# A graph layer on one core: the products of W1 and W2 ahead of weighted chunks 16 to 31, and the leaky step on ScalarE

**Profiler page.** One profiled execution on the slowest core, in us unless ns is written; L12 is line 12 of the kernel. 1 busy time (PEld: TensorE's weight loads), 2 busy tenths in 40 slices (PEclk: granted clock), 3 DMA queues, 4 the chain that ended last, 5 costly groups with the idle time before them and its releaser, 6 DMA issues.

```text
span 88.3 us, 1181 instructions
## 1 busy us (share of the span) xinstructions
PE 81.3 (92%) x398; PEld 65.3 (74%) x398; DVE 66.5 (75%) x114; ACT 47.0 (53%) x90; POOL 9.8 (11%) x20
## 2 busy tenths in 40 slices
PE   5999999999999950999999999999999999999970
PEld 3779777866888720888888888888888888888960
DVE  2899998988968999999439234384189399696990
ACT  5195997969797999028990055190247230220000
POOL 7000631710145020000000003000000000000000
PEclk9999999999999999999999999999999999999999
DMA  0984269999999907899000570000840000000024
GB/s 15 254 281 185 85 191 398 407 402 380 384 414 419 351 28 259 282 273 366 15 0 0 181 294 0 0 0 14 288 173 7 0 0 0 0 0 0 0 94 144
DMA packets 6805, 14.54 MB, mean 165 GB/s; under 512 B 784, under 2 KB 1040, under 8 KB 6800
## 3 DMA queue, kind: packets, MB, share of 16 engines
q1 hardware_dynamic: 5152, 9.23, 32.3%
q0 software_dynamic: 1648, 5.24, 17.4%
HBM read 9.75 MB, written 0.52 MB: 116 GB/s over the span
## 4 chain that ended last, share of the span: by engine, by line
PE 84%; DVE 10%; issue 2%; DVEq 1%
PE bank L705 37%; PE bank L746 15%; PE bank L821 13%; PE bank L657 10%; PE bank L669 3%; PE bank L760 3%; DVE w_lo L435 2%; DVE wdst_r L422 2%; PE bank L730 2%; PE bank L675 1%; DVE t_hi L519 1%; DVE t L519 1%; DVE t_lo L529 1%; DVE act_out L625 1%; DVE res L642 1%
## 5 line engine op out<-in xcount | busy, mean ns | idle before, releaser
L746 PE MATMUL bank<-wdst_r,src_r 128*128 128x512 f32 x64 | 15.6, 393 | 3.2 <-DVE wdst_r L422 3.2
L435 DVE TENSOR_TENSOR w_lo<-raw,w_hi 128x1024 fp32r<-128x1024 f32 x14 | 16.5, 1219 | 2.6 <-ACT w_hi L293 2.6
L746 PEld LDWEIGHTS bank<-wdst_r,src_r 128*128 128x128 f32 x64 | 11.9, 188 | 6.0 <-issue 3.6
L301 ACT ACTIVATE wdst_r<-onehot,ew_hi 128x256 fp32r<-128x256 bf16 x32 | 13.9, 500 | 0.0
L705 PE MATMUL bank<-w_hi,t_hi 128*128 128x512 f32 x52 | 13.4, 396 | 0.0
L705 PE MATMUL bank<-w_hi,t_lo 128*128 128x512 f32 x52 | 13.1, 393 | 0.0
L705 PEld LDWEIGHTS bank<-w_hi,t_lo 128*128 128x128 f32 x52 | 9.7, 188 | 2.1
L705 PE MATMUL bank<-w_lo,t_hi 128*128 128x512 f32 x44 | 11.2, 395 | 0.0
L705 PEld LDWEIGHTS bank<-w_hi,t_hi 128*128 128x128 f32 x52 | 9.5, 188 | 2.2 <-issue 0.3
L293 ACT ACTIVATE w_hi<-raw 128x1024 fp32r<-128x1024 f32 x10 | 10.0, 1052 | 0.9 <-DMA raw<-wt 0.9
L406 DVE TENSOR_TENSOR onehot<-iota,ed 128x512 bf16<-128x512 bf16 (+1 forms) x14 | 9.7, 760 | 0.0
(11 more groups left out here) (110 smaller groups left out, 107.6 us busy)
## 6 DMA issues: line engine op xcount, KB each, us to landing
raw<-wt SPq DMA_DIRECT2D x6, 1024.0 KB, 5.3
src_r<-onehot POOLq DMA_DIRECT2D x2, 1024.0 KB, 11.0
src_r<-onehot POOLq DMA_DIRECT2D x4, 512.0 KB, 5.2
raw<-w SPq DMA_DIRECT2D x2, 512.0 KB, 5.7
w_hi<-wt POOLq DMA_DIRECT2D x1, 1024.0 KB, 9.4
x_sb<-x SPq DMA_DIRECT2D x2, 256.0 KB, 3.0
row_bias<-rows SPq DMA_DIRECT2D x1, 512.0 KB, 12.1
row_bias<-rows SPq DMA_DIRECT2D x1, 256.0 KB, 2.6
```

The source lines that it names most:

```text
L301: nc.scalar.activation(wdst_r[:, c, part], onehot[:, c // QUAD, 1, c % QUAD], ACT.Copy, scale=scale[:, c:c + 1]).then_inc(made, 1)
L435: nc.vector.tensor_tensor(w_lo[slot][:, part], raw[:, s % RAW, part], w_hi[slot][:, part].bitcast(F32), ALU.subtract).then_inc(wlo_made, 1)
L746: mm = nc.tensor.matmul(aw_ps[m][:], src_r[:, c % SRC_RING, m * P:(m + 1) * P], wdst_r[:, c].rearrange("p t n -> p (t n)"), start=c == 0, ...
```

**Timings so far.**

| what | value |
|---|---|
| time, median of 3 runs | 90.62 us (90.14 to 91.82) |
| time of the profiled execution | 90.14 us |
| span of the profiled execution | 88.3 us |
| PE busy | 81.3 us (92%) |
| DVE busy | 66.5 us (75%) |
| ACT busy | 47.0 us (53%) |
| share of PE in the chain that ended last | 84% |
| share of DVE in that chain | 10% |
| ACT_TABLE_LOAD, one at the start of the program | 1.28 us |
| granted PE clock, all slices | 9 (90% or more) |

**Computes.**

```python
def prop(h):                       # norm_w = -dinv[row] * edge_weight * dinv[col]
    return segment_sum(norm_w[:, None] * h[row], col, num_segments=n)
Tx0 = xn                           # xn: layer norm of relu(layer norm of x), (256, 512)
out = Tx0 @ cheb_W[0].T
Tx1 = prop(Tx0)
out = out + Tx1 @ cheb_W[1].T
for k in range(2, 5):
    Tx2 = 2.0 * prop(Tx1) - Tx0
    out = out + Tx2 @ cheb_W[k].T
    Tx0, Tx1 = Tx1, Tx2
out = out + cheb_b
x_graph = where(out >= 0, out, 0.01 * out)
return xn @ lin_W.T + lin_b + x_graph
```

**Patch.** PE takes chunks 14 and 15 alone after W1's first product, then all that is left of W1 and all of W2, and then chunks 16 to 31 in one run. Before, chunks 14 to 17 stood after W1's first product, and chunks 18 to 31 after W2. DVE makes W2's low half ahead of the low halves of chunks 16 to 19; before it was the other way round. The leaky step moves from DVE, where it was one multiply and maximum, to ACT as a Prelu activation at the end of ACT's list.

```diff
@@ scalar
                     nc.scalar.activation(b_hi[i % 2][:, h], b32[k][:, h], ACT.Copy,
                                          scale=B_SCALE[k]).then_inc(bhi_made, 1)
 
+            for h in range(NH):
+                act.wait_ge(g_made, h + 1)
+                nc.scalar.activation(leaky[:, h], act_out[:, h], ACT.Prelu, alpha=0.01).then_inc(leaky_made, 1)
+
@@ vector
             low(1, 0)
             low(1, 1)
-            wdst_low(16, 4)
             low(2, 0)
             low(2, 1)
+            wdst_low(16, 4)
             wdst_low(20, 4)
             wdst_low(24, 4)
             wdst_low(28, 4)
@@ vector
-            def leaky_relu(h):
-                dve.wait_ge(g_made, h + 1)
-                nc.vector.scalar_tensor_tensor(out=leaky[:, h], in0=act_out[:, h], scalar=0.01,
-                                               in1=act_out[:, h], op0=ALU.mult, op1=ALU.max).then_inc(leaky_made, 1)
-
             graph_part(0)
-            leaky_relu(0)
             graph_part(1)
-            leaky_relu(1)
             dve.wait_ge(leaky_made, 1)
@@ tensor
             z_first(1, z_ps[4])
-            weighted(14, 4)
+            weighted(14, 2)
             z_second(1, z_ps[4])
             z_low(1, z_ps[4], y_done)
             z_high(2, z_ps[3])
             z_low(2, z_ps[3])
-            weighted(18, 14)
+            weighted(16, 16)
             z_high(3, z_ps[2])
```

**Forecast.** Where the change acts, TensorE was taken as bound by order of work, not its own rate; from 90.62 us, 3.0 us of wait and 0.1 us of tail gave 87.5 us, range 86.7 to 88.4.

**After the run.** The edit saved 3.6% of the run time.

| | before | after |
|---|---|---|
| median time | 90.38 us (90.12 to 91.82, 4 runs) | 87.00 us (86.93 to 87.06, 4 runs) |
| ratio | | 0.9636, 95% interval 0.9604 to 0.9667 |
| time of the profiled execution | 90.14 us | 86.93 us |
| span of the profiled execution | 88.3 us | 85.1 us |
| PE busy | 81.3 us (92%) | 81.4 us (96%) |

The change is faster by 3.6%. The two profiled executions differ by 3.21 us. PE does the same work (81.3 and 81.4 us busy); what is gone is time in which it stood still.

A forecast was written before the change was run, and what follows sets the result against it.

The forecast's parts named there:

- The main cause: TensorE, after chunk 15, idles 3.17 us until 35.27, waiting for VectorE's low half of chunks 16 and 17.
- a rest of 0.2: Before W1's low half, ready at 33.98, TensorE, done at 33.92, still waits 0.1 to 0.3 us; gain 3.0 us.
- the chain of waits: Before and after TensorE's 3.17 us idle time, the chain was said to stay on TensorE.
- No other wait appeared: VectorE makes chunks 28 to 31 by 41.2; W1's and W2's products end at about 41.4: no new wait.
- All later work moved with it: All work after the idle time is paced by TensorE and moves with the 3.0 us gain.
- The tail: At the end, VectorE loses two leaky passes of 0.69, but the last matmul bounds the end: 0.1 us gain.
- The Prelu table: Prelu's own table load, 1.28 us, falls whole into the tail: 88.9 us, within 2%; chance of within 2% 0.09.
- VectorE's new order: W2's low half follows on VectorE to 36.3, long before TensorE needs it at 39.6.

**Why the prediction was right.**

**The main cause.** The kernel before lost 3.17 us in one place: TensorE, done with chunk 15, waited for the low half of chunks 16 and 17, which VectorE wrote only after the low half of the weight W1. The change gives TensorE work whose operands are ready. With TensorE's new order alone the stage from the turn of the features (their transposition on TensorE) to W3's first product took 21.52 us, with the full change 21.53, before 24.51. With TensorE's order left as it was and only the low half of chunks 16 to 19 made earlier on VectorE, the wait fell to 0.90 us and the stage to 22.24. The stage follows the wait, by whichever engine's list it is shortened.

**The size.** Forecast were 3.17 less a rest of 0.2, so 3.0 us; the stage gave 2.98. The rest was named rightly: TensorE reaches W1's low half at the moment VectorE finishes it (it went on at 34.08; a rest of 0.1 to 0.3 us behind 33.92 was forecast). One reading of the forecast doesn't hold: the chain of waits was not on TensorE ahead of the idle time. It ran over VectorE from 27.57 us until 35.27 before, and from 27.59 until 34.08 after. Along this chain 1.19 us of the gain is VectorE's pass for chunks 16 to 19 (1.22 us), which TensorE no longer waits for; the other 1.78 are the eight matmuls of W1's second product, which TensorE now does in that time and not behind it. Under 0.1 us of idle time is left there. No other wait appeared: the run of chunks 16 to 31 began at 41.47 (forecast 41.4), with VectorE's last rows made at 40.83 (forecast 41.2).

**All later work moved with it.** Forecast because TensorE paces what follows; so it was. The last matmul ended at 82.55 instead of 85.52, 2.97 us earlier, so nothing was given back on the way.

**The tail.** Forecast was 0.1 us; it was 0.24, and 0.24 too in the run that moved the leaky step alone to ScalarE. The term was rightly bound by the last matmul, but left out the output queue (the store commands that SyncE issues). Before, VectorE was late, so its last two sums ended 0.33 us apart, and the last store was issued right behind the one before it (the two took 0.83 us, from 85.74 to 86.57). After, the first of these stores was issued at 82.24, the last at 83.04, alone, in 0.33 us. From the end of the last matmul to the end of the last issue that makes 1.05 us before and 0.82 after, and 0.82 again with the leaky step moved alone. Of the 0.23, 0.06 is the last sum, which ended 0.52 us behind the last matmul before and 0.46 after; the other 0.17 lies between that sum and the end of the issue. That the issue of the store ahead of it is the reason for the 0.17 is read from the traces; no run changed the stores alone.

**The Prelu table.** The forecast's strongest way to no gain was a table load of 1.28 us in the tail. It didn't come: ScalarE's groups in the profile after hold one load, at the start of the program, as before, and the leaky step (632 ns) costs what a copy of this size costs (634 ns):

```profile
L308 ACT ACT_TABLE_LOAD x1 | 1.3, 1283 | 0.7 <-PEq L877 0.7
L386 ACT ACTIVATE b_hi<-b_mem 128x512 fp32r<-128x512 f32 x2 | 1.3, 634 | 5.2 <-DVE b_mem L547 5.2
L391 ACT ACTIVATE leaky<-act_out 128x512 f32<-128x512 f32 x2 | 1.3, 632 | 4.2 <-DVE act_out L629 4.2
```

The Trainium skill, "ScalarE: Activation LUTs", section "Table sets: the hidden batching unit", says that tables are loaded as sets and that cheap functions such as relu, copy and identity are in every set; Prelu is not among those it names. Here one set served them all, Prelu too. Under "What ACT_TABLE_LOAD costs" that page of the Trainium skill gives about 1283 ns for the load itself, and about 2.7 us with the drain that goes with a switch to another set. The load in this trace took 1283 ns, and no run here has such a switch.

**What the forecast took for granted.** It named VectorE's new order (W2's low half ahead of that of chunks 16 to 19) as part of the mechanism. That part gave nothing: TensorE's order alone reached the same stage time, because with VectorE's old list W2's low half was made at 38.01 and wanted at 40.25. Without TensorE's new order, VectorE's new order made the stage 4.18 us longer.

**The half microsecond.** 87.5 us was forecast, 87.00 measured. The larger part is the starting point: the forecast subtracted from a median of three runs (90.62), while the profiled execution, whose rows it summed, took 90.14. From 90.14 the same 3.1 us give 87.04; it took 86.93.

**What to carry to other kernels.**

Where one engine waits once for several microseconds on a short product of another, look at what stands ahead of that product in the other engine's list and at what the waiting engine has ready: moving either shortens the wait by what it skips. When a change moves two lists at once, cost each alone; here one was the whole gain, and the other by itself a loss. Sum the rows of the execution that was profiled from that execution's own time, not from a median.

**What the runs showed of the hardware.**

A long idle time of TensorE cost its clock as well. In the run with VectorE's new order alone TensorE stood idle for 5.4 us; the granted clock fell in that time, read 0.50, that is 1.2 GHz of 2.4, from 38.2 to 42.0 us under full work, and was back at 1.00 after 44. The slow matmuls cost 1.92 us on top of the wait. The Trainium skill, "TensorE: Matmul & The Clock Gate", section "Part 1: The HAM clock gate", says that the clock has these two levels, set by how busy the engine has been; this trace agrees.

Over the runs of the experiments the mean granted clock of a whole execution went with the wait in the kernel's trace. With a wait of 5.4 us it was 0.963 to 0.980 in all four executions; with 3.1 to 3.2 us (the kernel before, and the one with only the leaky step moved) it was 0.962 to 0.981 in 23 of 29 and 1.000 in the other six; with 0.9 us or none (chunks 16 to 19 first on VectorE, and TensorE's order alone) it was 0.995 or more in all eight. The two traces with a wait of 3.1 to 3.2 us are at 1.000, so where the clock fell in the 23, and whether the wait is the reason, is not shown. The full change was not run beside these, so what it is worth in such executions is not shown either.
